# Attention layer: one table of places for each engine, and row maxima placed per head

### Which function is being tuned?

```python
xn = group_norm(x, n_weight, n_bias)                       # 8 groups
qkv = einsum('oc,bcn->bon', qkv_w, xn) + qkv_b             # 768 x 1024 per image
q, k, v = split into 4 heads of 64 channels
a = softmax(einsum('bhci,bhcj->bhij', q, k) * sc)          # 1024 x 1024 per head
o = einsum('bhij,bhcj->bhci', a, v)
y = x + einsum('oc,bcn->bon', p_w, o) + p_b
```

### Which lines change?

The shared places become one table for each engine. `MAX_AT` and `TURN_AT` get one row per head; the places of TensorE's products get a third number (0 ahead of the weighing of that tile, 1 behind it); ScalarE (`COPY_*`, `NORM_AT`, `RECIPROCAL_AT`), VectorE (`LOW_*`, `ADD_AT`, `UPPER_AT`, group norm) and GpSimd (`DIVIDE_AT`, `LOWER_AT`, `XNL_AT`) get their own. No product, evacuation or normalisation is added or taken away; a few waits on semaphores are added so that the order stays right, and the value tiles are waited for one after the other (tiles 2 and 6) and no longer both at tile 2. The functions `products0`, `turn_max` and the four `image` functions follow the tables.

```diff
-MAX_AT = (2, 2, 2, 3, 3, 4, 4, 5)
-TURN_AT = 6
-V_AT = ((0, 0), (0, 1))
-QK_AT = {1: ((0, 4), (0, 6)), 0: ((2, 4), (2, 6))}
-STATS_AT, GROUP_AT, RSTD_AT, AFFINE_AT = (0, 3), ((0, 5), (0, 7)), (1, 0), (1, 1)
-NORM_AT = (((1, 2), (1, 3)), ((1, 4), (1, 5)))
-EMPTY_AT, RECIPROCAL_AT, OUT_AT = 1, 2, 5
-PROJ_AT = {1: ((3, 0), (3, 1)), 0: ((1, 0), (1, 1))}
+MAX_AT = ((0, 2, 3, 3, 4, 4, 5, 5), (2, 2, 3, 3, 4, 5, 5, 6), (0, 1, 2, 2, 3, 4, 5, 6), (0, 1, 1, 2, 5, 5, 6, 6))
+TURN_AT = (6, 7, 7, 7)
+V_AT = ((0, 0, 1), (0, 2, 0))
+QK_AT = {1: ((0, 6, 0), (0, 7, 0)), 0: ((2, 3, 1), (2, 5, 0))}
+GROUP_AT = ((0, 2, 0), (0, 3, 1))
+PROJ_AT = {1: ((2, 7, 1), (3, 2, 0)), 0: ((1, 1, 0), (1, 1, 0))}
+COPY_V_AT = ((0, 0), (0, 2))
+COPY_QK_AT = {1: ((0, 6), (0, 7)), 0: ((2, 3), (2, 5))}
+LOW_V_AT = ((0, 0), (0, 2))
+LOW_QK_AT = {1: ((0, 6), (1, 1)), 0: ((2, 3), (2, 5))}
+ADD_AT = {1: ((2, 7), (3, 3)), 0: ((1, 1), (1, 1))}
+STATS_AT = (0, 0)
+SPREAD_AT = (0, 2)
+VAR_AT = (0, 3)
+RSTD_AT = (0, 3)
+AFFINE_AT = (0, 6)
+NORM_AT = (((1, 0), (1, 0)), ((1, 5), (1, 7)))
+XNL_AT = ((1, 3), (2, 1))
+EMPTY_AT = 1
+COPY_AT = 2
+RECIPROCAL_AT = {1: (2, 3), 0: (0, 6)}
+DIVIDE_AT = {1: (2, 2), 0: (0, 6)}
+UPPER_AT = {1: (2, 5), 0: (0, 7)}
+LOWER_AT = {1: (2, 5), 0: (0, 6)}
...
-                order += [("max", (h + 1) % HEADS0, i) for i in range(8) if MAX_AT[i] == j]
-                if j == TURN_AT:
+                order += [("max", (h + 1) % HEADS0, i) for i in range(8) if MAX_AT[h][i] == j]
+                if j == TURN_AT[h]:
                     order.append(("maxT", (h + 1) % HEADS0))
-            order += [("v", u) for u in range(2) if V_AT[u] == (h, j)]
-            order += [("qk", 1, what) for what in range(2) if QK_AT[1][what] == (h, j)]
-            if not last:
-                order += [("group", second) for second in (False, True) if GROUP_AT[second] == (h, j)]
-                order += [("qk", 0, what) for what in range(2) if QK_AT[0][what] == (h, j)]
-            order += [("proj", 1, m) for m in range(2) if PROJ_AT[1][m] == (h, j)]
-            if not first:
-                order += [("proj", 0, m) for m in range(2) if PROJ_AT[0][m] == (h, j)]
+            for at in ((h, j, 0), (h, j, 1)):
+                order += [("v", u) for u in range(2) if V_AT[u] == at]
+                order += [("qk", 1, what) for what in range(2) if QK_AT[1][what] == at]
+                if not last:
+                    order += [("group", second) for second in (False, True) if GROUP_AT[second] == at]
+                    order += [("qk", 0, what) for what in range(2) if QK_AT[0][what] == at]
+                order += [("proj", 1, m) for m in range(2) if PROJ_AT[1][m] == at]
+                if not first:
+                    order += [("proj", 0, m) for m in range(2) if PROJ_AT[0][m] == at]
...
-                for i in range(5, 8):
-                    it = sl["max", h, i]
+                newest = {sl.slot_of("max", h, i): sl["max", h, i] for i in range(JT)}
+                newest.pop(sl.slot_of("maxT", h), None)
+                for it in newest.values():
                     pe.wait_ge(it.free, it.filled)
...
+                        blocks(b, sl, (h, j, 0), first, last)
                         if j >= LAG:
-                            if h == 0 and j == LAG:
-                                it = sl["v", 0]
-                                pe.wait_ge(it.free, it.filled)
-                                it = sl["v", 1]
-                                pe.wait_ge(it.free, it.filled)
+                            for u in range(2):
+                                if h == 0 and j == LAG + 4 * u:
+                                    it = sl["v", u]
+                                    pe.wait_ge(it.free, it.filled)
                             weigh(b, h, j - LAG)
                         elif h > 0:
                             weigh(b, h - 1, JT - LAG + j)
                         elif not first:
                             weigh(b - 1, HEADS0 - 1, JT - LAG + j)
...
+                        blocks(b, sl, (h, j, 1), first, last)
...
-                                    if t == 0:
-                                        it = sl["qk", 1, 1]
-                                        act.wait_ge(it.free, it.filled)
+                                    it = sl["qk", 1, 1]
+                                    act.wait_ge(it.free, it.filled)
...
-                            divide(2 * b + h // 2)
-                            lower_out(2 * b + h // 2)
-                        for t in range(CT):
-                            if NORM_AT[t][1] == (h, j) and not last:
-                                lower_normed(b + 2, t)
+                        for pair in range(2):
+                            if not (first and pair == 0):
+                                if DIVIDE_AT[pair] == (h, j):
+                                    divide(2 * b + pair)
+                                if LOWER_AT[pair] == (h, j):
+                                    lower_out(2 * b + pair)
+                        if not last:
+                            for t in range(CT):
+                                if XNL_AT[t] == (h, j):
+                                    lower_normed(b + 2, t)
```

More of the change, by code:

```diff
@@ L103, in __init__, with slot_of @@
         self.at = {name: before + k for k, name in enumerate(order)}
+    def slot_of(self, *name):
+        return self.at[name] % len(self.slots)
     def __getitem__(self, name):
@@ L438, in _, with blocks @@
             pe.wait_ge(bias_made, 1)
+            def blocks(b, sl, at, first, last):
+                for u in range(2):
+                    if V_AT[u] == at:
+                        values(sl, u)
+                for what in range(2):
+                    if QK_AT[1][what] == at:
+                        qk(sl, b + 1, 1, what)
+                if not last:
+                    for second in (False, True):
+                        if GROUP_AT[second] == at:
+                            group(sl, b + 2, second)
+                    for what in range(2):
+                        if QK_AT[0][what] == at:
+                            qk(sl, b + 2, 0, what)
+                for m in range(CT):
+                    if PROJ_AT[1][m] == at:
+                        project(sl, 2 * b + 1, 0, 1, m)
+                for m in range(CT):
+                    if PROJ_AT[0][m] == at and not first:
+                        project(sl, 2 * b, 1, 0, m)
             def image(b, sl, first=False, last=False):
@@ L445, in image @@
                             for i in range(JT):
-                                if MAX_AT[i] == j:
+                                if MAX_AT[h][i] == j:
                                     row_scores(sl, b, h + 1, i)
-                            if j == TURN_AT:
+                            if j == TURN_AT[h]:
                                 turn_max(sl, (h + 1) % HEADS0)
-                        for u in range(2):
-                            if V_AT[u] == (h, j):
-                                values(sl, u)
+                        blocks(b, sl, (h, j, 0), first, last)
                         if j >= LAG:
-                            if h == 0 and j == LAG:
-                                it = sl["v", 0]
-                                pe.wait_ge(it.free, it.filled)
-                                it = sl["v", 1]
-                                pe.wait_ge(it.free, it.filled)
+                            for u in range(2):
+                                if h == 0 and j == LAG + 4 * u:
+                                    it = sl["v", u]
+                                    pe.wait_ge(it.free, it.filled)
                             weigh(b, h, j - LAG)
@@ L559, in normalise_whole @@
             def normalise_whole(images, t):
+                act.wait_ge(gn_made, GN_OPS * images)
                 if needed(CT * (images - 1) + t):
@@ L590, in image @@
                         for u in range(2):
-                            if V_AT[u] == (h, j):
+                            if COPY_V_AT[u] == (h, j):
                                 copy_v(sl, b, u)
@@ L594, in image @@
                             log_sum(4 * b + h, (h - 1) % HEADS0)
-                        if j == RECIPROCAL_AT and h % 2 == 0 and not (first and h == 0):
-                            reciprocal_sums(2 * b + h // 2)
+                        for pair in range(2):
+                            if RECIPROCAL_AT[pair] == (h, j) and not (first and pair == 0):
+                                reciprocal_sums(2 * b + pair)
                         for what in range(2):
-                            if QK_AT[1][what] == (h, j):
+                            if COPY_QK_AT[1][what] == (h, j):
                                 copy_qk(sl, 2 * b + 2, 1, what)
@@ L604, in image @@
                                 if (h, j) == NORM_AT[t][0]:
-                                    if t == 0:
-                                        it = sl["qk", 1, 1]
```

(34 more changed lines are left out.)

### What does the profiler show before the change?

The page is one execution under the profiler, slowest core; times in us unless marked ns, Lnnn a source line. Parts: engine busy times, 40 slices in busy tenths (PEclk is TensorE's granted clock), DMA queues, the critical chain, the costliest instruction groups (busy, mean ns, idle before and its releaser), DMA issues. The chain is left out here.

```text
span 2952.7 us, 37304 instructions
## 1 busy us (share of the span) xinstructions
PE 2665.8 (90%) x12280; PEld 2105.3 (71%) x12280; DVE 1787.3 (61%) x1858; ACT 1990.3 (67%) x2232; POOL 1857.4 (63%) x815
## 2 busy tenths in 40 slices
PE   4899999999999999999999999998589999999996
PEld 3777776777777777777767777776467777787875
DVE  3655646556555555646556465553588787878761
ACT  3666666666766666666676666666277878787874
POOL 2667677676776777677676876767235444454543
PEclk8999999999999999999999999999699999999998
DMA  3124323233222233222243222231200101010101
GB/s 100 43 58 108 84 57 78 57 80 89 79 72 63 71 75 103 71 63 72 57 102 90 57 78 57 76 73 37 86 29 29 57 29 56 30 56 32 53 15 43
DMA packets 56128, 189.35 MB, mean 64 GB/s; under 512 B 8083, under 2 KB 10390, under 8 KB 56086
## 3 DMA queue, kind: packets, MB, share of 16 engines
q1 hardware_dynamic: 56086, 188.80, 23.6%
HBM read 54.55 MB, written 33.55 MB: 30 GB/s over the span
## 5 line engine op out<-in xcount | busy, mean ns | idle before, releaser
L812 POOL TENSOR_TENSOR p_l<-p_f,p_u 128x1024 fp32r<-128x1024 f32 x512 | 1222.4, 2400 | 568.7 <-ACT p_u L531 566.3
L526 ACT ACTIVATE p_f<-slot 128x1024 f32<-128x1024 f32 x512 | 524.7, 1025 | 473.3 <-PE slot L379 470.1
L646 DVE TENSOR_REDUCE neg_max<-slot 128x1 f32<-128x1024 f32 x512 | 598.0, 1214 | 133.6 <-PE slot L352 132.8
L531 ACT CAST p_u<-p_f 128x1024 fp32r<-128x1024 f32 x512 | 537.6, 1050 | 16.2
L352 PE MATMUL slot<-key,qry 128*128 128x512 f32 x1024 | 316.0, 411 | 84.2 <-DVE yt L679 27.0
L398 PE MATMUL av<-p_l,v_on 128*128 128x512 f32 x1024 | 331.9, 405 | 43.7 <-POOL p_l L812 42.6
L377 PE MATMUL slot<-qry,key 128*128 128x512 f32 x1024 | 327.6, 401 | 14.9 <-DVEq L717 11.0
L393 PE MATMUL av<-p_u,v_on 128*128 128x512 f32 x1024 | 333.2, 407 | 5.3 <-DVE o_n L664 5.3
L395 PE MATMUL av<-p_u,v_lo 128*128 128x512 f32 x1024 | 327.4, 401 | 0.0
L379 PE MATMUL slot<-qry,key 128*128 128x512 f32 x1024 | 321.6, 395 | 0.0
L1416 DVE SCALAR_TENSOR_TENSOR conv<-y_pad,tap,conv 128x1024 f32<-128x1024 f32 x224 | 288.4, 1287 | 36.4 <-ACT conv L1225 27.8
(11 more groups left out here) (183 smaller groups left out, 5108.8 us busy)
## 6 DMA issues: line engine op xcount, KB each, us to landing
qry<-qk_u SPq DMA_DIRECT2D x128, 256.0 KB, 4.8
key<-qk_u SPq DMA_DIRECT2D x128, 256.0 KB, 4.7
xt<-in_x SPq DMA_DIRECT2D x16, 1024.0 KB, 7.3
yt<-in_x SPq DMA_DIRECT2D x16, 1024.0 KB, 4.8
key<-qk_l SPq DMA_DIRECT2D x64, 256.0 KB, 5.0
qry<-qk_l SPq DMA_DIRECT2D x64, 256.0 KB, 4.6
layer_out<-yt SPq DMA_DIRECT2D x16, 1024.0 KB, 4.9
y_in<-layer_out SPq DMA_DIRECT2D x16, 1024.0 KB, 4.8
```

The lines of the kernel that those rows point to most:

```text
L526: nc.scalar.activation(p_f[:, g % WHOLE_RING, :], src[:], ACT.Exp, scale=SCALE).then_inc(it.free, 1)
L531: nc.scalar.copy(p_u[:, g % RING, :], p_f[:, g % WHOLE_RING, :]).then_inc(p_u_ready, 1)
L646: nc.vector.tensor_reduce(neg_max[:, i:i + 1], src[:], AX.X, ALU.max, negate=True).then_inc(it.free, 1)
L812: nc.gpsimd.tensor_tensor(p_l[:, g % RING, :], p_f[:, g % WHOLE_RING, :], p_u[:, g % RING, :].bitcast(F32), ALU.subtract).then_inc(p_l_rea ...
```

### What were the times without the change?

| | before |
|---|---|
| median of 3 runs | 2956.03 us (2954.15 to 2956.29) |
| profiled execution | 2954.44 us, its span 2952.7 us |
| PE busy | 2665.8 us (90%) |
| PEld busy (weight loads, beside PE) | 2105.3 us (71%) |
| ACT busy | 1990.3 us (67%) |
| POOL busy | 1857.4 us (63%) |
| DVE busy | 1787.3 us (61%) |
| PE busy from 1000 to 1500 us (attention) | 466.02 of 500 us, granted clock 0.99 |
| ACT, POOL, DVE busy in the same stretch | 329.89, 359.20, 286.34 us |
| PE busy from 2300 to 2952 us (second layer) | 599.95 of 652 us |

### What happened to the run time?

New time over old: 0.9457, so faster.

The kernel takes 2794.52 us (2793.78 to 2796.4, 4 runs) against 2955.28 us before: a ratio of 0.9457, 95% interval 0.9441 to 0.9473, or 161 us less. Forecast were 2896 us, 2850 to 2942.

A forecast was written before the change was run, and what follows sets the result against it. TensorE was taken to bound the attention layer, so only its waits could move the time: 53.7 us of waits gone, plus 29 for p_l and p_f, minus 24 for late turns, about 60 off 2956, giving 2896 us, range 2850 to 2942.

The forecast's parts named there:

- what bounds the layer: Attention layer: TensorE bounds it, working in order; no matmul added or removed, so time moves only by its waits.
- the named waits: TensorE's waits in the attention layer for projection sums, v_lo and VectorE's queue: all three expected to go, 53.7 us.
- the projection's sums: Scores and maxima behind the projection wait for VectorE's sums: 27.0 us, expected to go with a weighing between them.
- the values: Wait on v_lo: 15.7 us, expected to be freed as values no longer crowd the image's first two tiles.
- VectorE's queue: Wait on the queue of VectorE: 11.0 us, expected to be freed by group means earlier and behind a weighing.
- the late turn: Three of four heads turn maxima in tile 7; next scores wait for the placed row: 0.5 us in 48 heads, 24 us lost.
- The group means: Group means come earlier and behind a weighing, claimed to free the 11.0 us on VectorE's queue.
- half of the waits for p_l and p_f: Waits of 41.8 and 17.3 us, laid on bunched GpSimd and ScalarE work; spreading it expected to save about 29 us.
- the sum: Whole layer: 53.7 + 29 - 24, about 60 us off 2956, so 2896 us.
- The strongest way to a slower kernel: Late turns and late keys cost 112 us against 83 us gained, about 2985 us; chance of slower 0.11.
- keys late by 2 us twice per image: Keys asked for sooner after their products stop TensorE 2 us twice in each of 16 images; part of the 112 us.

### Why was the prediction right and wrong?

**The main cause.** TensorE works in order through its some 8,000 matmuls of the attention layer, so the time is these matmuls plus the gaps between them, counted from start to start against the 0.465 us of an undisturbed pair of 512-column matmuls. The change took 161 us of gaps, 234.7 to 73.3: 82 us ahead of the row maxima (108.0 to 26.5), 59 us ahead of the weighing with GpSimd's p_l (62.8 to 3.5), the rest ahead of the others. The maxima are the largest part. Before, three of them stood in tile 2 of every head against three slots of PSUM, beside the scores that need one too. With the old row alone put back into the new kernel it took 2907.4 us, 113 us more, and the gaps ahead of the maxima were 108.9 us in place of 26.5. Of the 113 us 51 stand ahead of other products, nearly all at the one of the values that now followed three maxima. The row does not do it alone: with every other table at its old places the new rows took 3040.45 us, more than the old kernel, because keys and sums were not ready where the row now wanted them; with head 3 left at the old row it took 2915.1 us. So the gain is that of a row and tables that fit each other, and it can't be split into shares that add up: the other tables with the old row are worth 48 us, three of the four new rows with the old tables 40 us, both together 161 us.

**Right in the main: what bounds the layer.** The prediction said that only TensorE's waits could move the time. The gaps account for the change within 1 us; 20 us of them are matmuls slowed by a low clock behind waits, of which more below.

**Right that the named waits go, wrong in why.** It expected the waits for the projection's sums, the values and VectorE's queue, 53.7 us, to go. Only 0.7 us of them is left (a wait of 10.9 us is new at the end of the image loop, see the late turn). The reason given for the first, a weighing between the projection and the maxima, was not the one: with the projection put back behind the weighing the wait did not return, and the kernel took 2811.9 us. In the old kernel the addition stood on VectorE behind steps of the group normalisation, one of which took 2.27 us in 14 images, and these moved away; that is read from the trace, and no run moved them alone. The group means, expected to come behind a weighing, stood behind one before; what changed is their tiles, and the first now stands ahead of one.

**Wrong: the maxima had no term of their own.** The prediction laid the waits ahead of the maxima on the projection, the values and ScalarE's bunched work, gave nothing for spreading the maxima, and left out the 11.8 us in 37 waits for the reductions themselves. In the run with the new tables but three maxima together the named waits were gone as well, yet 59.7 us of waits for ScalarE to read the scores' slot stood ahead of the maxima in their place, with 17.1 us for VectorE to round queries or keys. Where slots are short, taking away one wait uncovers the next.

**Wrong in size: half of the waits for p_l and p_f, 29 us.** Both went almost whole, 59.1 to 1.2 us. The prediction laid them on bunched divisions and normalisations. With those back at their old places (2860.2 us) only 11 us of gaps ahead of p_l returned, nearly all ahead of the first weighing in head 2. With the old row of maxima in the new kernel none returned there, though that for p_f did. With three new rows in the old kernel the gaps ahead of p_l fell from 62.8 to 18.5 us. So spread maxima remove most of them, and the other tables remove them all without spread maxima. Why spread maxima help is an argument: a tile without a maximum is short, its five pairs last 2.33 us (5 x 0.465), against 2.40 us of GpSimd for its p_l, and the old row had four such tiles one after the other, 6, 7, 0 and 1, in which GpSimd could make up nothing. No run separated this, and the new kernel with the old row has the same four tiles without a wait for p_l, so they alone do not make one.

**Wrong in place, near in size: 24 us for the late turn.** The prediction gave 0.5 us to each of 48 heads that turn their maxima in tile 7. In heads 1 and 2 the next scores start 2.8 us late in all 16 images together: three pairs of a weighing, 1.4 us, cover the 1.22 us of placing. Head 3 pays. Its turn is the last work ahead of the end of the image loop, and the first scores of an image stand 16.9 us late in all. Of these 1.7 are the kernel's start, so it is about 1 us at each of the 15 passages from one image to the next. In the three kernels whose head 3 turns in tile 6 (the kernel before, the new one with the old maxima, and the old one with three new rows, 2955.3, 2907.4 and 2915.1 us) it is 2.1 to 2.2 us in all; in all others 16.8 to 17.2. So the late turn costs about 15 us, in one place. The timeline of the changed kernel there:

```profile
636.64 0.30 PEld L398 LDWEIGHTS slot<-qry,key 128*128 128x128 f32 x2 [1.19 <-issue]
636.65 0.72 PE L398 MATMUL slot<-qry,key 128*128 128x512 f32 x2 [0.75 <-PEq L427]
```

PEq is TensorE's own sequencer, and L427 is the slot passed on at the end of an image. That the wait for the placed row holds up the loop's own instructions behind it is an argument, not shown.

**Wrong: the sum counted only idle time that the profile shows.** This is the step with the largest miss: 57 of the 161 us (161 - 104) are in no idle row. Counted gap by gap in the two traces, 23 of them hide behind waits that the rows do show, 20 are matmuls slowed in stretches of low clock, 11 are starts so little late that the records still overlap, and 3 are idle times too short for the rows. Perfetto Trace Analysis in the Trainium skill, section Tensor Engine Instruction (MATMUL, LD_WEIGHTS), says that the profiler computes the end of a matmul from its size and does not observe it. The trace agrees: pairs that start 0.465 us apart are shown 0.63 us long, so each wait looks about 0.16 us shorter than it is. And behind waits the clock can fall, which costs time too. The timeline of PE before shows both: 1.93 us of idle are 2.55 us from start to start (609.27 - 606.72), 2.08 us over the 0.465 of a pair, and then the pairs start 0.69 to 0.86 us apart for a while.

```profile
606.72 0.62 PE L352 MATMUL slot<-key,qry 128*128 128x512 f32 x2
609.27 1.19 PE L352 MATMUL slot<-key,qry 128*128 128x512 f32 x4 [1.93 <-DVE yt L679]
610.47 0.89 PE L393 MATMUL av<-p_u,v_on 128*128 128x512 f32 x2
611.16 1.05 PE L395 MATMUL av<-p_u,v_lo 128*128 128x512 f32 x2
612.01 1.05 PE L398 MATMUL av<-p_l,v_on 128*128 128x512 f32 x2
612.87 1.05 PE L377 MATMUL slot<-qry,key 128*128 128x512 f32 x2
```

The granted clock there (the number behind the five busy times) is 0.50, 1.2 GHz, with 1.00 before and behind it:

```profile
600.00:607.00 7.00, 6.93 (x31) 5.55 (x30) 4.50 (x7) 4.68 (x7) 6.30 (x4) 1.00 0.99 220
...
610.90:614.30 3.40, 3.40 (x10) 2.62 (x9) 2.84 (x3) 0.00 (x0) 0.66 (x1) 0.50 0.81 308
614.50:620.00 5.50, 5.50 (x25) 4.46 (x24) 4.00 (x4) 5.21 (x6) 3.09 (x2) 1.00 0.52 191
```

Eleven of the layer's images had such a stretch behind this wait; from start to start each lost 1.3 to 1.6 us, 16 us together. The new kernel has none in its attention layer between its start (104.7 us) and its last 10 us.

**The strongest way to a slower kernel.** Forecast were a late turn at 1 us per head and keys late by 2 us twice per image, 2985 us. The keys were the true risk: with the new row in the old kernel TensorE waited for them 72.1 us, up to 4.8 us at once. In the changed kernel they cost 14 us past the start, where they are made one tile earlier.

### What carries over to other kernels?

Where one engine bounds the time and works in order, count its gaps from start to start and not by the idle time shown; the sum should match the time that a change takes, and names the product ahead of which each gap stands. With few slots in turn, spread products that need the same evacuating engine so that no more stand together than are free, and give each place where an accumulator is copied a product of about that length ahead of the next write. Then move producer and consumer together: a better row in one table, without the tables that feed it, cost 3% here.

### What did the runs show of the hardware?

- Behind one wait of 1.93 us the granted clock fell from 1.00 to 0.50, in 11 images; behind two other such waits of the same kernel it stayed at 1.00:

```profile
736.50:740.00 3.50, 3.23 (x13) 2.35 (x14) 3.50 (x4) 0.82 (x1) 1.08 (x1) 1.00 0.90 323
```

- With the old row in the new kernel it fell too, behind two waits of 1.13 and 1.75 us in a tile:

```profile
1053.20:1056.50 3.30, 3.30 (x15) 3.30 (x16) 2.20 (x2) 0.00 (x0) 1.05 (x1) 0.50 0.00 0
```

- The granted clock of such stretches is one of two values, 0.50 or 1.00. TensorE: Matmul & The Clock Gate in the Trainium skill, section What's actually happening, says that the chip throttles by default and activity lets the clock up, with 1.2 and 2.4 GHz as the two levels; the trace agrees, as matmuls of 512 columns start 0.425 us apart in the low stretch (0.85 for a pair). The same page, section Back-to-back issue gap, has a formula for the gap of an isolated matmul; an estimate by it for 512 columns is 427 ns at 1.2 GHz, which the 425 ns here fit, and 216 ns at 2.4 GHz, where this kernel shows 232.5 ns.
- With the clock up, 256 columns start 0.11 to 0.12 us apart, in proportion to their size, though each has a weight load of 0.19 us beside it in the records. The loads run beside the matmuls and in the records overlap each other:

```profile
639.54 0.28 PE L324 MATMUL slot<-qkv_u,xn_u 128*128 128x256 f32 x1
639.54 0.19 PEld L324 LDWEIGHTS slot<-qkv_l,xn_u 128*128 128x128 f32 x1
639.65 0.28 PE L324 MATMUL slot<-qkv_l,xn_u 128*128 128x256 f32 x1
639.66 0.19 PEld L324 LDWEIGHTS slot<-qkv_u,xn_l 128*128 128x128 f32 x1
639.77 0.28 PE L324 MATMUL slot<-qkv_u,xn_l 128*128 128x256 f32 x1
```

- A VectorE step on 128x2 numbers, 0.16 us elsewhere, took 2.25 to 2.27 us in 14 images of the old kernel. In each it started 0.14 to 0.16 us behind an operation of GpSimd on 128x1024 numbers and ended 0.02 us behind that one's end (605.60 + 2.27 against 605.45 + 2.39). In one other image it started first, by 0.14 us, and took 0.16 us. Why is not shown.
